# Thirteen edits to the order of an attention-plus-FFN kernel, among them the place of the last down product

## The chip, the cores and the metric

The kernel runs on one core of one Trainium2 chip, as one launch. The time is device time in microseconds (us), from the start of the program to its end. Five engines run their own instruction streams and wait for each other on semaphores: TensorE (PE; its weight loads are shown as PEld), VectorE (DVE), ScalarE (ACT), GpSimd (POOL) and SyncE (SP), which here only issues transfers. A wait stops all that stands behind it on the same engine.

## The reference

For four sequences (B = 4) of 256 tokens by 256 channels:

```python
x = x + attn(cond(x, side, side, w1, u1, cond_512), w_qkv, b_qkv, w_out, b_out)
x = x + ffn(cond(x, side, side, w2, u2, cond_512), W_up, W_gate, W_down)
# cond: ek = exp(min(k, 30)); a = a*decay + ek*v and b = b*decay + ek, scanned forward and backward over tokens
#       euk = exp(min(u + k, 30)); num = nf + nb - ek*v + euk*v; den = df + db - ek + euk
#       out = sigmoid(x) * num / max(den, 1e-8) * (0.8 + 0.2*tf);  tf = sigmoid(sum(cond_512))
# attn: 16 heads of width 16, causal softmax(q k^T / 4) v, then w_out
# ffn: ternary-quantised weights; (silu(x Wu^T) * (x Wg^T)) Wd^T, hidden width 1024
```

Each sequence is independent of the others; inside one, the second line needs the first line's x.

## The kernel before

A sequence is called a block here, b = 0 to 3. Channels lie on the 128 partitions (two tiles, CT = 2) and tokens along the free dimension. Work of neighbouring blocks is interleaved by hand: in the loop over b (lines 490, 821 and 1193, one per engine) an engine takes block b's attention, f = b - 1's FFN and the conditioning scans of b + 1 in an order that is simply the order of the code. Nothing is scheduled at run time.

**Conditioning.** `forward` and `backward` (lines 583, 593) are scans on DVE over `ek` (half 1) and `ek*v` (half 0), c = 0 for the attention's conditioning and c = 1 for the FFN's. DVE adds the extra term and the two directions, bounds the denominator, ACT takes its reciprocal by Ln and Exp (`first_reciprocal`), DVE refines it with two products and writes `wkv1` (`first_wkv`) or `wkv2` (`second_wkv`). POOL makes the products `ek*v` and `euk*v` (`values_of_keys`, `extra_products`); for block 0 DVE makes them itself (lines 785, 790). For later blocks the keys are bounded ahead of the exponential in `k_top` and `uk_top`, by POOL (`bound_keys`, `bound_sums`). There are three `ek` buffers for four blocks, so `key_exp(3)` overwrites block 0's keys and waits for all of block 0's scans of c = 1 (line 334).

**Attention.** PE projects queries and keys from `wkv1` into two PSUM tiles. ACT writes their high fp16 halves, DVE the low ones, and SP copies all of them into `stack` in a fixed order: key high, key low, query high, query low (lines 214 to 222). PE makes six score tiles, `scores(b, 0..5)`, DVE takes their row maxima, PE turns the maxima, ACT negates them (`minus_maxima`) and SP sends them into `stack`. Then PE makes six transposed score tiles (`score_t`), which alternate between two PSUM tiles, ACT exponentiates each (`exp_probs`) and PE multiplies them with the values (`weigh`). Row reciprocals, `normalize`, `project` and `residual` follow.

**FFN.** `ffn_input` on DVE makes the input `x2` and its fp16 high and low parts. For each of 8 hidden tiles PE does `up_gate(f, e)`, ACT `silu_up`, DVE `gate`. Two tiles form a group: its high half is cast by ACT (`high_hidden`), its low half is made by POOL (`low_hidden`), and PE adds the group's product with `down(f, g)`. For the last group, g = 3, DVE makes both halves (`last_halves`, line 747), and `down(f, 3)` stands ahead of `score_t(b, 2)` (line 1264). ACT holds one function table at a time: `log_and_exp()` loads the table for exponentials (line 329) after the last Silu of a block.

The last block's FFN has no attention beside it; its functions are named `tail_...`.

## Time and profile before

| what | value |
|---|---|
| runs shown | 181.08 and 181.7 us, median 181.39 |
| the profiled execution | 182.64 us, its span 180.9 us |
| mean granted TensorE clock | 0.981 |
| busy share of the span | DVE 87%, PE 82%, ACT 63%, PEld 54%, POOL 28% |
| block boundaries (start of the attention's residual on DVE) | 60.85, 98.79, 135.51 us for blocks 0, 1, 2 |

The span runs from the first to the last instruction; the profiled execution is 1.74 us longer than its span, for start and end. Busy shares are means over stages with different limits, so a stage has to be read for itself: which engine is idle there, and what ended its idle time. In the rows below a line of a timeline is: start in us, duration in us, engine, source line, operation, tile written <- tiles read, shapes, count, and in brackets the idle time before it and its releaser. Neighbouring instructions of one kind are merged.

### The profile page before, as it was taken

What the parts mean: (1) busy time and instruction counts of PE and PEld (TensorE: products, weight loads), DVE (VectorE), ACT (ScalarE), POOL (GpSimd) and SP (SyncE); (2) the same over time, 40 slices, a digit from 0 to 9 for tenths busy, and PEclk for the clock granted to TensorE, in tenths of its full rate; (3) what the DMA queues carried; (4) which work ended last, traced back from release to release, by engine and by line L of the source; (5) the groups of instructions that cost most, each with busy time, mean ns of one, the idle gap of its engine ahead of it and who ended that gap; (6) DMA issues with size and microseconds to landing.
All of it is one profiled execution on the core that took longest, in us unless ns stands there. A gap on an engine that the chain in (4) does not pass through costs nothing. (4 is left out here: it accounts for less than half of the span.)

```text
span 180.9 us, 3815 instructions
## 1 busy us (share of the span) xinstructions
PE 147.4 (82%) x1544; PEld 97.4 (54%) x1544; DVE 156.5 (87%) x262; ACT 114.6 (63%) x181; POOL 51.0 (28%) x49
## 2 busy tenths in 40 slices
PE   0009597973999899999899699997998999997991
PEld 0009383331348656764586357744764676785880
DVE  0799968999999979999998999999769999986672
ACT  2639766999777843589357534883583358885540
POOL 8700032999700059340000194400002223000000
PEclk9999789998799999999999999999999999999999
DMA  4999213000000400000132000000320000010001
GB/s 111 353 432 424 103 35 139 4 0 2 0 5 0 174 4 0 0 5 0 58 110 69 0 4 0 2 4 10 135 91 0 0 5 4 4 62 2 0 4 58
DMA packets 5706, 10.91 MB, mean 60 GB/s; under 512 B 760, under 2 KB 4024, under 8 KB 5304
## 3 DMA queue, kind: packets, MB, share of 16 engines
q1 hardware_dynamic: 5400, 10.52, 15.3%
q10 hardware_dynamic: 288, 0.14, 0.6%
q8 instruction: 12, 0.20, 0.4%
q14 instruction: 6, 0.05, 0.1%
HBM read 6.43 MB, written 1.05 MB: 41 GB/s over the span
## 5 line engine op out<-in xcount | busy, mean ns | idle before, releaser
L245 POOL TENSOR_TENSOR extra<-extra,k_t 128x512 f32<-128x512 f32 x7 | 8.9, 1268 | 84.2 <-DVE fwd L589 40.9
L676 DVE TENSOR_REDUCE row_max<-wide 128x4 f32<-128x1024 f32 (+1 forms) x24 | 28.7, 1213 | 0.6 <-PE wide L1039 0.6
L437 ACT ACTIVATE silu<-attn_ps,up_scale 128x256 f32<-128x256 f32 x24 | 11.2, 473 | 24.6 <-PE attn_ps L986 22.1
L399 ACT ACTIVATE probs<-wide 128x1024 f32<-128x1024 f32 x24 | 23.9, 1020 | 3.2 <-PE wide L1064 2.6
L589 DVE TENSOR_TENSOR_SCAN fwd<-decay,ek 128x256 f32<-128x256 f32 x32 | 21.1, 704 | 0.0
L601 DVE TENSOR_TENSOR_SCAN bwd<-ek,decay 128x255 f32<-128x255 f32 x32 | 21.0, 706 | 0.0
L270 POOL TENSOR_TENSOR hid_lo<-hid,hid_hi 128x512 f16<-128x512 f32 x9 | 12.4, 1380 | 14.3 <-ACT hid_hi L444 14.3
L1184 PE MATMUL wide<-ones 128*128 128x128 f32 x24 | 4.4, 362 | 14.0 <-DVE fwd L776 14.0
L986 PE MATMUL attn_ps<-x_lo,w_tern 128*128 128x256 f16 x96 | 13.9, 273 | 1.2 <-DVE x_lo L701 1.2
L986 PE MATMUL attn_ps<-x_hi,w_tern 128*128 128x256 f16 x96 | 14.3, 274 | 0.0
L1034 PE MATMUL wide<-mask_qk,identity_b 128*128 128x256 bf16 (+1 forms) x48 | 11.0, 311 | 3.6 <-DMA stack<-halves 1.9
L1086 PE MATMUL attn_ps<-probs,v_pad 128*32 128x256 f32 (+1 forms) x192 | 13.0, 344 | 0.7 <-ACT probs L399 0.6
L951 PE MATMUL turn_ps<-wkv,wqkv 128*128 128x256 f32 x32 | 9.6, 451 | 4.0 <-DVE wkv L647 4.0
L1086 PE MATMUL attn_ps<-probs,ones_pad 128*32 128x256 f32 (+1 forms) x192 | 12.7, 336 | 0.0
L744 DVE TENSOR_TENSOR hid<-silu,attn_ps 128x256 f32<-128x256 f32 x24 | 9.8, 409 | 2.5 <-ACT silu L437 2.3
L1184 PEld LDWEIGHTS wide<-ones 128*128 128x128 f32 x24 | 4.2, 275 | 13.9 <-issue 13.9
L263 POOL TENSOR_SCALAR uk_top<-k_t,vec 128x768 f32<-128x768 f32 (+1 forms) x4 | 10.9, 2735 | 0.4
L986 PEld LDWEIGHTS attn_ps<-x_lo,w_tern 128*128 128x128 f16 x96 | 9.2, 98 | 2.9 <-DVE x_lo L701 1.8
L1059 PE MATMUL wide<-mask_kq,identity_b 128*128 128x256 bf16 (+1 forms) x36 | 8.5, 319 | 2.2 <-DMA stack<-neg_max 2.2
L951 PEld LDWEIGHTS turn_ps<-wkv,wqkv 128*128 128x128 f32 x32 | 6.8, 225 | 6.4 <-DVE wkv L647 2.8
L986 PEld LDWEIGHTS attn_ps<-x_hi,w_tern 128*128 128x128 f16 x96 | 8.2, 98 | 3.6 <-issue 1.5
L1012 PE MATMUL acc_ps<-hid_lo,w_tern 128*128 128x256 f16 x64 | 9.7, 273 | 0.1
(144 smaller groups left out, 343.3 us busy)
## 6 DMA issues: line engine op xcount, KB each, us to landing
stack<-halves SPq DMA_DIRECT2D x24, 128.0 KB, 2.1
w_raw<-wup_d SPq DMA_DIRECT2D x1, 1024.0 KB, 11.4
w_raw<-wgate_d SPq DMA_DIRECT2D x1, 1024.0 KB, 13.1
w_raw<-wdown_d SPq DMA_DIRECT2D x1, 1024.0 KB, 15.0
out_d<-x_t SPq DMA_DIRECT2D x4, 256.0 KB, 2.3
wqkv<-wqkv_d SPq DMA_DIRECT2D x1, 768.0 KB, 7.2
k_t<-k_d SPq DMA_DIRECT2D x1, 768.0 KB, 8.5
x_t<-x_d SPq DMA_DIRECT2D x1, 768.0 KB, 9.9
```

The costliest lines, as they stand in the source:

```text
L263: nc.gpsimd.tensor_scalar(uk_top[c][:, :, ct * T:(ct + 1) * T], k_t[:, 2 - c:B, ct, :], vec[:, u:u + 1], CLAMP, ALU.add, ALU.min).then_inc ...
L270: nc.gpsimd.tensor_tensor(hid_lo[:, g % 2], hid[:, g % 2], hid_hi[:, g % 2], ALU.subtract).then_inc(hidlo_done, 1)
L399: nc.scalar.activation(probs[:, j, :], flat(wide[j % 2][:, :, :]), ACT.Exp, scale=SOFTMAX_SCALE).then_inc(prob_done, 1)
L437: nc.scalar.activation(silu[:, e % 2], up, ACT.Silu, scale=up_scale[:, 0:1]).then_inc(silu_done, 1)
L589: nc.vector.tensor_tensor_scan(fwd[c][:, half, ct * T:(ct + 1) * T], d, ek[b % 3][:, half, ct * T:(ct + 1) * T], 0.0, ALU.mult, ALU.add).t ...
L601: nc.vector.tensor_tensor_scan(bwd[c][:, half, at], ek[b % 3][:, half, after], d, 0.0, ALU.add, ALU.mult).then_inc(bwd_done[c], 1)
L676: nc.vector.tensor_reduce(out, src, AX.X, ALU.max).then_inc(max_done, 1)
L744: nc.vector.tensor_tensor(hid[:, g % 2, e % EG], silu[:, e % 2], gated, ALU.mult).then_inc(hid_done, 1)
L951: mm = nc.tensor.matmul(bank[:, et, :], wqkv[:, dt, at:at + P], wkv1[:, dt, :], start=(et == 0 and dt == 0), stop=(dt == CT - 1), skip_gro ...
L986: mm = nc.tensor.matmul(attn_ps[:, e % 2, w * T:(w + 1) * T], w_tern[w][:, at:at + P], half[:, dt, :], start=(w == 0 and dt == 0 and x == ...
L1034: nc.tensor.matmul(tile[:, a, :, width - P:width], identity_b[:, :], mask_qk[:, :].unsqueeze(1).broadcast_to([P, per, P]), start=True, sto ...
L1086: mm = nc.tensor.matmul(attn_ps[lo:lo + 32, what, ct * T + q0:(ct + 1) * T], left, prob[:, i % 2, i // 2, :], start=(j == 0), stop=(second ...
```

## The change

It is thirteen edits at once. None changes what is computed.

1. ACT issues the transfer of `cond_b` ahead of that of `vec`.
2. POOL instead of DVE makes block 0's two products, ahead of its masks; DVE computes only what `first_gate(0)` needs of `gain` and `decay` ahead of it, the rest behind.
3. PE runs three more filler products behind the refined reciprocal of block 0.
4. `bound_keys` and `bound_sums` move from POOL to DVE, around the low halves of block 0.
5. DVE's `forward(1, 0, 0)` moves behind `first_gate(1)`.
6. ACT takes `minus_maxima(0)` ahead of the second ternary cast; the third moves into block 1, ahead of its first Silu, and `key_exp(3)` moves behind `exp_probs(0, 3)`.
7. `ffn_input` makes `x2` once on DVE; ACT casts the high part (`high_input`), DVE the low one, with half of a forward scan between.
8. ACT casts the high half of the last hidden group (`high_hidden(f, 3)`), behind the table load; DVE makes only the low half, behind `bound_denominator`.
9. DVE's `forward(1, b, 1)` moves behind `first_wkv(b + 1)`.
10. PE takes `down(f, 3)` behind `weigh(b, 1)`, in the last block behind `tail_weigh(1)`.
11. In block 1 PE takes the first two up-and-gate products' high parts ahead of the scores.
12. ACT takes `first_reciprocal(1, b)` ahead of `high_halves(b + 1, 0)`.
13. The last block's last hidden group is split into its two tiles (`tail_halves`), and PE waits for each alone.

```diff
+            values_of_keys(0)
+            extra_products(0, 0)
...
-            bound_keys()
-            pool.wait_ge(vec_in, 16)
-            bound_sums(1)
-            bound_sums(0)
             values_of_keys(2)
...
+            def high_input(b):
+                for ct in range(CT):
+                    act.wait_ge(x2_done, 2 * b + ct + 1)
+                    nc.scalar.activation(x2_hi[:, ct, :], x2[:, ct * T:(ct + 1) * T],
+                                         ACT.Copy).then_inc(x2hi_done, 1)
...
-                nc.scalar.activation(hid_hi[:, g % 2], hid[:, g % 2], ACT.Copy).then_inc(hidhi_done, 1)
...
+                nc.scalar.activation(hid_hi[:, g % 2], hid[:, g % 2],
+                                     ACT.Copy).then_inc(hidhi_done if g < NG - 1 else last_hi, 1)
+
+            act.dma_start(cond_b[:, :, :], cond_d.partition_broadcast(P)).then_inc(cond_in, 16)
             act.dma_start(vec[:, :], vec_d).then_inc(vec_in, 16)
-            act.dma_start(cond_b[:, :, :], cond_d.partition_broadcast(P)).then_inc(cond_in, 16)
...
                     tanh_x1(f)
+                    high_input(f)
...
+                    if b == 1:
+                        ternary_weights(2)
                     for e in range(ET):
...
                     log_and_exp()
+                    high_hidden(f, NG - 1)
                     exp_probs(b, 0)
...
                     if more:
+                        first_reciprocal(1, b)
                         high_halves(b + 1, 0)
-                        first_reciprocal(1, b)
...
                     ternary_weights(0)
+                    minus_maxima(0)
                     ternary_weights(1)
                     key_exp(2)
-                    minus_maxima(0)
-                    ternary_weights(2)
-                    key_exp(3)
                     exp_probs(0, 0)
                     exp_probs(0, 1)
                     first_reciprocal(0, 1)
                     exp_probs(0, 2)
                     extra_exp(0, 2)
                     exp_probs(0, 3)
+                    key_exp(3)
                     exp_probs(0, 4)
...
+            def bound_sums(c, tiles=range(CT)):
+
+                for ct in tiles:
+                    u = V_U + 2 * c + ct
+                    nc.vector.tensor_scalar(uk_top[c][:, :, ct * T:(ct + 1) * T], k_t[:, 2 - c:B, ct, :],
+                                            vec[:, u:u + 1], CLAMP, ALU.add, ALU.min).then_inc(uk_top_done[c], 1)
+
...
-                    nc.vector.scalar_tensor_tensor(x2_hi[:, ct, :], x2[:, part], 1.0, wkv2[:, b, part],
-                                                   ALU.add, ALU.mult).then_inc(x2hi_done, 1)
+                    nc.vector.scalar_tensor_tensor(x2[:, part], x2[:, part], 1.0, wkv2[:, b, part],
+                                                   ALU.add, ALU.mult).then_inc(x2_done, 1)
+
+            def low_input(b):
                 dve.wait_ge(x2hi_done, 2 * b + 2)
-                nc.vector.scalar_tensor_tensor(x2[:, :], x2[:, :], 1.0, wkv2[:, b, :],
-                                               ALU.add, ALU.mult).then_inc(x2_done, 1)
-                dve.wait_ge(x2_done, b + 1)
                 nc.vector.tensor_tensor(flat(x2_lo[:, :, :]), x2[:, :], flat(x2_hi[:, :, :]),
                                         ALU.subtract).then_inc(x2lo_done, 1)
 
...
-            def last_halves(b):
-
...
+            def last_low(b):
+
+                dve.wait_ge(last_hi, b + 1)
                 dve.wait_ge(down_done, NG * b + 2)
-                nc.vector.tensor_copy(hid_hi[:, 1], hid[:, 1]).then_inc(last_hi, 1)
-                dve.wait_ge(last_hi, b + 1)
                 nc.vector.tensor_tensor(hid_lo[:, 1], hid[:, 1], hid_hi[:, 1], ALU.subtract).then_inc(last_lo, 1)
+
+            def tail_halves(e):
+
+                f, i = B - 1, e % EG
+                dve.wait_ge(hid_done, ET * f + e + 1)
+                dve.wait_ge(down_done, NG * f + 2)
+                nc.vector.tensor_copy(hid_hi[:, 1, i], hid[:, 1, i]).then_inc(last_hi, 1)
+                dve.wait_ge(last_hi, B + i)
+                nc.vector.tensor_tensor(hid_lo[:, 1, i], hid[:, 1, i], hid_hi[:, 1, i],
+                                        ALU.subtract).then_inc(last_lo, 1)
+
...
-                    dve.wait_ge(prod_done[0], b + 1)
+                    if not half:
+                        dve.wait_ge(prod_done[0], b + 1)
...
             clamp_keys(0)
-            dve.wait_ge(ek_done, 1)
-            nc.vector.tensor_tensor(ek[0][:, 0, :], ek[0][:, 1, :], flat(k_t[:, 0]), ALU.mult).then_inc(ekv_done, 1)
-            clamp_extra(0, 0)
             dve.wait_ge(cond_in, 16)
             nc.vector.tensor_reduce(tsum[:, :], cond_b[:, :, :], AX.X, ALU.add).then_inc(tsum_done, 1)
-            dve.wait_ge(ex_done[0], 1)
-            nc.vector.tensor_tensor(extra[0][:, 0, :], extra[0][:, 1, :], flat(k_t[:, 0]),
-                                    ALU.mult).then_inc(prod_done[0], 1)
+            clamp_extra(0, 0)
...
+            dve.wait_ge(half_done, 1)
+            dve.wait_ge(decayw_done, 1)
+            for i in range(2):
+                nc.vector.tensor_scalar(decay[:, i, :, 0], half_tf[:, :], decay_w[:, i:i + 1], None,
...
+            first_gate(0)
+
             nc.vector.tensor_scalar(gain[:, 1, :, 0], tf[:, :], -0.1 * X_SCALE, -0.4 * X_SCALE,
                                     ALU.mult, ALU.add).then_inc(gain_done, 1)
-            dve.wait_ge(half_done, 1)
-            dve.wait_ge(decayw_done, 1)
-            for i in range(4):
+            for i in range(2, 4):
...
             for half in (1, 0):
                 backward(1, 0, half)
+            bound_sums(0)
+            bound_sums(1, (0,))
             low_halves(0, 1)
             clamp_extra(0, 1)
             low_halves(0, 0)
-            for half in (1, 0):
-                forward(1, 0, half)
+            bound_sums(1, (1,))
+            bound_keys()
+            forward(1, 0, 1)
 
...
-                        forward(0, b + 1, 0)
+                        forward(0, b + 1, 0, (0,))
+                    low_input(f)
+                    if more:
+                        forward(0, b + 1, 0, (1,))
                     maxima(b, 0)
...
                     gate(f, 7)
-                    last_halves(f)
                     if more:
                         bound_denominator(0, b + 1)
+                    last_low(f)
+                    if more:
                         backward(1, b, 1)
                         backward(1, b, 0)
-                    forward(1, b, 1)
                     if more:
                         refine(0, b + 1)
                         gate_first(b + 1)
                         first_wkv(b + 1)
+                    forward(1, b, 1)
                     forward(1, b, 0)
                     if more:
...
                     dve.wait_ge(bo_total, 1)
                     nc.vector.tensor_tensor(bo_v[:, :], acc_ps[:, 1, 0:2], vec[:, V_BO:V_BO + 2],
                                             ALU.add).then_inc(bo_done, 1)
+                    forward(1, 0, 0)
                     add_extra(1, 0)
...
+            for e in range(ET):
+                g = e // EG
+                gate(f, e)
+                if e % EG == 0 and g:
+                    tail_low(g - 1)
+                if g == NG - 1:
+                    tail_halves(e)
...
                     for e in range(EG):
+                        if g == NG - 1 and b == B - 1:
+                            pe.wait_ge(last_hi if half is hid_hi else last_lo, B + e)
...
                 nc.tensor.matmul(wide[0][:, 0, 0:P], ones[:, :], ones[:, :], start=True, stop=True)
+            pe.wait_ge(recn_done[0], 1)
+            for _ in range(3):
+                nc.tensor.matmul(wide[0][:, 0, 0:P], ones[:, :], ones[:, :], start=True, stop=True)
             pe.wait_ge(wqkv_in, 16)
...
                         values(b)
+                    if b == 1:
+
+                        up_gate(f, 0, 0)
+                        up_gate(f, 1, 0)
                     scores(b, 0)
                     scores(b, 1)
-                    for part in range(2):
+                    for part in range(b == 1, 2):
                         up_gate(f, 0, part)
                         up_gate(f, 1, part)
...
                     down(f, 2, 1)
-                    down(f, 3)
                     for j in range(2, NT):
                         tail_score_t(j)
                         if j < NT - 1:
                             tail_weigh(j - 2)
+                        if j == 3:
+                            down(f, 3)
                     tail_project(0)
...
                 down(f, 2, 1)
-                down(f, 3)
                 score_t(b, 2)
                 weigh(b, 0)
                 score_t(b, 3)
                 weigh(b, 1)
+                down(f, 3)
                 score_t(b, 4)
```

Three places of the order. First ACT in block 0, where `neg_max` is written by `minus_maxima` and `ek<-k_top` is `key_exp(2)` and `key_exp(3)`; before:

```order
L480 ACTIVATE w_raw<-w_raw,w_inv 128x2048 x3
L487 ACTIVATE w_tern<-w_raw,round_neg 128x2048 x2
L338 ACTIVATE ek<-k_top 128x512
L395 ACTIVATE neg_max<-turn_ps 16x256
L487 ACTIVATE w_tern<-w_raw,round_neg 128x2048
L338 ACTIVATE ek<-k_top 128x512
L399 ACTIVATE probs<-wide 128x1024 x2
```

and now:

```order
L480 ACTIVATE w_tern<-w_raw,round_neg 128x2048
L381 ACTIVATE neg_max<-turn_ps 16x256
L480 ACTIVATE w_tern<-w_raw,round_neg 128x2048
L324 ACTIVATE ek<-k_top 128x512
L385 ACTIVATE probs<-wide 128x1024 x2
L342 ACTIVATE rec<-fwd 128x512
L344 ACTIVATE rec<-rec 128x512
L385 ACTIVATE probs<-wide 128x1024
L332 ACTIVATE extra<-uk_top 128x512
L385 ACTIVATE probs<-wide 128x1024
L324 ACTIVATE ek<-k_top 128x512
L385 ACTIVATE probs<-wide 128x1024
```

The negated maxima have one cast less ahead of them, the third cast is gone from here, and the fourth block's keys stand between the fourth and the fifth `probs`.

Second, DVE in blocks 1 and 2 behind the last `gate` (`hid<-silu,attn_ps`); before:

```order
L744 TENSOR_TENSOR hid<-silu,attn_ps 128x256
L751 CAST hid_hi<-hid 128x512
L753 TENSOR_TENSOR hid_lo<-hid,hid_hi 128x512
L618 TENSOR_SCALAR fwd<-fwd 128x512
L601 SCALAR_TENSOR_TENSOR bwd<-ek,decay 128x255 x4
L589 SCALAR_TENSOR_TENSOR fwd<-decay,ek 128x256 x2
L628 TENSOR_TENSOR err<-fwd,rec 128x512
```

and now:

```order
L751 TENSOR_TENSOR hid<-silu,attn_ps 128x256
L626 TENSOR_SCALAR fwd<-fwd 128x512
L758 TENSOR_TENSOR hid_lo<-hid,hid_hi 128x512
L609 SCALAR_TENSOR_TENSOR bwd<-ek,decay 128x255 x4
L636 TENSOR_TENSOR err<-fwd,rec 128x512
L641 SCALAR_TENSOR_TENSOR err<-err,rec 128x512
L647 TENSOR_TENSOR fwd<-fwd,sig_x 128x512
L655 SCALAR_TENSOR_TENSOR wkv<-fwd,gain,err 128x512
L597 SCALAR_TENSOR_TENSOR fwd<-decay,ek 128x256 x4
```

The cast is gone from DVE, and the two forward scans stand behind the write of `wkv`, with the other two.

Third, ACT at the same place, from the last Silu on:

```order
L429 ACTIVATE silu<-attn_ps,up_scale 128x256
L315 ACT_TABLE_LOAD
L436 ACTIVATE hid_hi<-hid 128x512
L385 ACTIVATE probs<-wide 128x1024 x2
```

The cast that DVE's `hid_lo` waits for stands behind a table load and ahead of the first `probs`.

## Rows read from the trace of the kernel before

**Rows 1.** The page: busy us, share of the span, instructions, by engine

```profile
PE 147.4 (82%) x1544; PEld 97.4 (54%) x1544; DVE 156.5 (87%) x262; ACT 114.6 (63%) x181; POOL 51.0 (28%) x49
```

**Rows 2.** The transfers view: issues, KB, us from issue to landing

```profile
cond_b<-cond_d ACTq DMA_DIRECT2D x1, 128.0 KB, 5.8
vec<-vec_d ACTq DMA_DIRECT2D x1, 8.0 KB, 4.3
```

**Rows 3.** Timeline of the first 10 us, DVE and ACT

```profile
7.85 0.20 ACT L457 ACTIVATE exp_t<-tsum 128x4 f32<-128x4 f32 x1 [1.21 <-DVE tsum L788]
8.97 0.61 DVE L804 TENSOR_SCALAR decay<-half_tf,decay_w 128x4 f32<-128x4 f32 x4
9.62 1.28 DVE L589 TENSOR_TENSOR_SCAN fwd<-decay,ek 128x256 f32<-128x256 f32 x2
```

**Rows 4.** Timeline of PE: the key projection of block 0

```profile
20.55 3.58 PE L951 MATMUL turn_ps<-wkv,wqkv 128*128 128x256 f32 x8 [2.21 <-DVE wkv L647]
```

**Rows 5.** A window of 1 us: busy PE, PEld, DVE, ACT, POOL; PEclk; DMA

```profile
21.00:22.00 1.00, 1.00 (x4) 0.73 (x4) 1.00 (x3) 0.50 (x2) 0.00 (x0) 0.50 0.03 8
```

**Rows 6.** Timeline, 20 to 52 us: DVE, POOL and SP

```profile
20.98 2.42 DVE L601 TENSOR_TENSOR_SCAN bwd<-ek,decay 128x255 f32<-128x255 f32 x4
25.03 0.88 DVE L661 SCALAR_TENSOR_TENSOR halves<-turn_ps,vec,halves 128x256 f16<-128x256 f32 x2 [1.63 <-ACT halves L379]
27.05 1.25 SPq L218 DMA_DIRECT2D stack<-halves  x2
38.29 1.92 DVE L589 TENSOR_TENSOR_SCAN fwd<-decay,ek 128x256 f32<-128x256 f32 x2
44.61 1.61 DVE L601 TENSOR_TENSOR_SCAN bwd<-ek,decay 128x255 f32<-128x255 f32 x2
47.56 1.65 DVE L628 TENSOR_TENSOR err<-fwd,rec 128x512 f32<-128x512 f32 x1
51.31 0.15 DVE L899 TENSOR_TENSOR bo_v<-acc_ps,vec 128x2 f32<-128x2 f32 x1
25.09 1.27 POOL L245 TENSOR_TENSOR extra<-extra,k_t 128x512 f32<-128x512 f32 x1 [17.20 <-ACT halves L379]
35.77 11.21 POOL L263 TENSOR_SCALAR uk_top<-k_t,vec 128x768 f32<-128x768 f32 x4
```

**Rows 7.** Groups by line and shape: busy us, mean ns | idle before

```profile
L618 DVE TENSOR_SCALAR fwd<-fwd 128x512 f32<-128x512 f32 x6 | 2.5, 424 | 0.1
L698 DVE SCALAR_TENSOR_TENSOR x<-x,wkv 128x512 f32<-128x512 f32 x3 | 2.1, 692 | 0.1
```

**Rows 8.** Timeline, block 0's probabilities: ACT and PE

```profile
40.67 0.36 ACT L395 ACTIVATE neg_max<-turn_ps 16x256 f16<-16x256 f32 x1
42.90 0.39 PE L1059 MATMUL wide<-mask_kq,identity_b 128*128 128x256 bf16 x2 [2.20 <-DMA stack<-neg_max]
51.40 1.03 ACT L399 ACTIVATE probs<-wide 128x1024 f32<-128x1024 f32 x1 [0.84 <-PE wide L1064]
55.36 2.00 PE L951 MATMUL turn_ps<-wkv,wqkv 128*128 128x256 f32 x8
```

**Rows 9.** Timeline of block 1 from the last Silu on: ACT, DVE, PE

```profile
78.37 1.28 ACT L329 ACT_TABLE_LOAD   x1
78.38 0.42 DVE L744 TENSOR_TENSOR hid<-silu,attn_ps 128x256 f32<-128x256 f32 x1 [0.19 <-ACT silu L437]
78.84 0.66 DVE L751 CAST hid_hi<-hid 128x512 f16<-128x512 f32 x1
80.74 0.39 PE L1059 MATMUL wide<-mask_kq,identity_b 128*128 128x256 bf16 x2
86.88 1.99 PE L951 MATMUL turn_ps<-wkv,wqkv 128*128 128x256 f32 x8 [0.90 <-DVE wkv L647]
96.02 0.68 DVE L680 TENSOR_TENSOR heads_t<-attn_ps,row_rec 128x512 f32<-128x512 f32 x1
```

**Rows 10.** Timeline of DVE: the first gate of block 1

```profile
67.38 0.42 DVE L744 TENSOR_TENSOR hid<-silu,attn_ps 128x256 f32<-128x256 f32 x1 [0.98 <-ACT silu L437]
```

45 lines of the change are left out of this document (19 added, 26 removed).

## The prediction

> **What bounds the kernel now.** I read the page's busy shares first, then the granted clock, then the timelines engine by engine around each edited line. DVE is busy 87% of the span and PE 82% [rows 1], so neither is the bound alone: the span is a chain of stages in each of which one of them, or ACT's fixed order, ends the last wait. What the reader should see in the rows: at the start ACT waits 1.21 us for a sum that stands behind a product on DVE [rows 3]; in block 0 PE's key projection takes 3.58 us at a granted clock of 0.50, the lower of the two levels, 1.2 GHz [rows 4, 5], against 2.00 for the same eight passes at the full clock [rows 8]; DVE instructions stretch while POOL works [rows 6]; and in block 1 DVE runs on without a gap behind the last `gate` while ACT loads a table [rows 9].
>
> The sum is made against the profiled execution, 182.64 us with a span of 180.9; that is 1.25 above the median of the runs shown, so a change of the span is carried over to the median, 181.39. A shift of an event is written with minus for earlier.
>
> **Start, edits 1 to 3.** DVE loses two products, and ACT's wait of 1.21 [rows 3]; without that wait ACT could have gone on at 6.64. But ACT's chain to `exp_t` begins with `vec`, which now stands behind `cond_b` on the same queue. `vec` took 4.3 us from issue, `cond_b` 5.8 [rows 2]. Earliest it lands 0.5 later than before, latest when `cond_b` lands today, 1.9 later. I take the middle, 1.2 later: `exp_t` starts at 6.64 + 0.8 = 7.45, since by my estimate ACT was still busy with the key exponential for 0.4 after `vec` had landed. From `exp_t` to the first scan are 1.77 us [rows 3], less two of the four decays (half of 0.61) and a `gain`: 1.4. The scan starts at 8.85, so **-0.8**; bounds -1.4 and 0. The three fillers shorten PE's idle time of 2.21 us ahead of the projection. The clock fell just behind that idle time [rows 4, 5]; kept up, the keys come 3.58 - 2.00 = 1.6 earlier. The other bound is 0.
>
> **DVE between the projection and the scores, edit 4.** That gain meets DVE. Its backward scans end at 23.40 and it then idles 1.63 [rows 6]. Now: 23.40 - 0.8, + 0.4 for the delayed decays and gain, + two bounds of 512 elements at 0.42 [rows 7] and one of 768, which I estimate at 0.54 from the same row: 24.4. POOL's product, 1.27 long, is released by the keys' high halves [rows 6], which now come while DVE is in its scans and bounds; before, it ran beside an instruction that reads PSUM. A meeting costs 0 to 1.1; I take 0.55. The low key halves start at 24.95 instead of 25.03. SP issues in fixed order, so the query's high halves follow behind the key's low ones: 24.95 + 0.85 + 0.6 = 26.4 instead of 27.05 [rows 6]. The scores come **-0.65**. With no meeting and the early `vec` it is -1.2; with two meetings it is +1.3.
>
> POOL's 11.21 us of bounds stretched DVE's scans at 38.29 by 0.66 (1.92 against some 1.26), at 44.61 by 0.37, and one more instruction of that stretch by as much; a POOL product took 0.96 out of `err` at 47.56 (1.65 against 0.69) [rows 6]. These 2.36 go, but the product for the third block now falls at about 41, between DVE's additions: +0.7. So `bo_v`, at 51.31, comes at 51.31 - 0.65 - 2.36 + 0.7 = 49.0.
>
> **A rule against it.** A DVE product stretched to 1.65 beside a POOL product, but beside four POOL instructions of some 2.8 each the scans lost only 0.4 to 0.7 apiece [rows 6]; so I price a meeting by rows, at half a POOL product. The Trainium skill, "SBUF — State Buffer", section "SBUF: two separate sides", says that the pair of ports which DVE and GpSimd share is an exclusive lock, held for the whole instruction, and the loser blocks fully. By that rule both of POOL's products ahead of the scores would cost up to their whole length; it is the second rival below. Its first half the trace bears out, its second not.
>
> **ACT in block 0, edits 5 and 6.** `neg_max` waited for casts and a key exponential, 40.67 [rows 8], though the maxima end at about 38.3. It now comes 1.9 earlier relative to them, and PE's idle time of 2.20 ahead of the transposed scores [rows 8] shrinks by that. This gain is then blocked: `key_exp(3)` waits for `forward(1, 0, 0)`, which moved behind `bo_v`: 49.0 + 0.1 + 1.26 = 50.35, then 0.55 for the exponential, so the fifth `probs` starts at 50.9 instead of 51.40 [rows 8]. The late next is the sixth, -0.7. PE sits idle for some 3 us ahead of it and its clock may fall again, price 0 to 1.6 as in rows 4; most of it would lie on two weighings, so I take 0.3. The key projection at 55.36 [rows 8] and with it block 0's residual come **-0.4**, bounds -2.0 and +2.5.
>
> **Block 1.** Edit 7 takes a 512-wide pass, 0.69 [rows 7], off DVE; the cast on ACT hides behind half a forward scan. But the first Silu of block 1 now waits for the third ternary cast, about 2 us on ACT, and the first `gate` already waited 0.98 for that Silu [rows 10]. The pass saved is lost there: **+0.15**, between -0.6 (edit 11 pays) and +0.6.
>
> Edits 8 to 10: the last `gate` ends at 78.80 and ACT's table load at 79.65 [rows 9]. The cast stands behind the load, so the high half is there at 80.25. DVE does its 0.42 bound, waits until then, some 1.05, and makes the low half; it saves 0.66 [rows 9] and pays 1.05, so the backward scans start 0.4 late. `wkv1` still comes some 0.7 early, since 1.26 of forward scans moved behind it. PE cannot use that: the cast delays the first `probs` by 0.55, so `score_t(b, 2)` comes at 81.25 instead of 80.74, and `down(f, 3)`, eight passes or 0.9, now stands between the second weighing and `score_t(b, 4)`, where it had filled a wait. The key projection starts at 87.3 instead of 86.88 [rows 9]. The second conditioning's denominator is late too, 0.4 + 0.1, and with it DVE's whole chain to `normalize`, from 96.02 to 96.6 [rows 9]: **+0.6**, bounds 0 and +1.
>
> **Blocks 2 and 3.** No ternary cast stands ahead of the first Silu there, so the pass of 0.69 counts, **-0.6** each. The same wait for the cast costs +0.1 in block 2, where DVE has no scans of a fifth block to do and idles, and +0.35 in block 3: the cast there cost DVE less, and everything to the end hangs on its scans. **Tail, edit 13:** an extra cast and subtraction for tile 6, a shorter pair for tile 7 and two passes fewer on PE: 0, within 0.3.
>
> **Sum:** -0.4 + 0.15 + 0.6 - 0.6 + 0.1 - 0.6 + 0.35 = -0.4. The profiled execution would be 182.2, the median **181.0 us**. A measurement of this kernel can tell about 2%, 3.6 us, from no change.
>
> **Rivals.**
> - *Every cover holds* (chance 0.20). `vec` lands early, no POOL product meets the bounds, PE's clock stays, the ternary cast and the last cast are hidden. The residual of block 0 comes -2.0, block 1 -0.6, block 2 -1.0, block 3 -0.6: -4.2, or 177.2. For it: DVE sheds some 5 us of work and 2.36 of stretching and is the busiest engine. Against it: the table load has a row, and so has what waits for it.
> - *DVE's bounds and POOL's products shut each other out ahead of the scores* (0.13). One mechanism: two products of 1.27 block DVE in full, the scores come +1.3 instead of -0.65, `forward(1, 0, 0)` ends at 52.3, `key_exp(3)` holds ACT, PE idles and its clock falls for the whole 1.6. The residual of block 0 is at -0.4 + 2.0 + 1.3 = +2.9, the time 184.3; if the bounds also run at the rate of the 0.69 pass instead of the 0.42 one, 185.2. It decides from low key halves later than about 25.9. For it: the 1.65 row; against: the scan rows.
> - *The moved down product and the late cast cost the same in every block* (0.15): +0.6 instead of +0.1 and +0.35, and the clock stays as forecast: 181.8.
>
> The forecast itself has 0.52. The range takes in the first rival's time and most of the second: **177.2 to 184.2**. Faster by over 2%: the better half of the first rival and a little of the forecast's spread, 0.16; slower by over 2%: the second rival's upper end, 0.08; within 2%: 0.76.
>
> **What would show it.** The first scan near 8.85; a granted clock of 1.0 at 20 to 24 us; low key halves near 25; `key_exp(3)` ending its wait with a forward scan, and PE idle some 3 us ahead of it; in blocks 1 to 3 DVE idle about 1 us ahead of `hid_lo`, released by ACT's cast; `score_t(b, 2)` 0.5 later relative to the last `gate`. Forecast and sum are wrong if DVE has no such wait, or if block 0 ends over 1.5 us from where I put it.

## The result and the profile after

The changed kernel takes **189.38 us** (median of 11 runs, 188.73 to 190.65) against 181.72 (10 runs beside it, 181.08 to 183.1): ratio 1.0415, 95% interval 1.0383 to 1.0447. It is 4.2% slower; the forecast was 181.0 and the range ended at 184.2. The profiled execution took 188.73 us, its span is 186.9 us, 6.0 more than before.

Runs of one kernel fall here into two groups some 1.5 us apart (the kernel before: 180.8 to 181.9 and 182.3 to 183.2, one at 184.0), so a difference of medians under 1.5 us is weak unless it holds group for group, and the traces, stretch by stretch, carry the finer readings. Medians leave out three executions that ran long, 488.8 us in e5 and 184.9 and 185.4 in e7.

The page of the changed kernel, busy by engine, answers [rows 1]. DVE's share falls from 87% to 83% because the span grew; its busy time is hardly less, 155.8 against 156.5:

```profile
PE 148.8 (80%) x1550; PEld 98.5 (53%) x1550; DVE 155.8 (83%) x261; ACT 118.1 (63%) x190; POOL 39.7 (21%) x46
```

The transfers view of the changed kernel answers [rows 2]; the load of block 0's keys is added:

```profile
k_t<-k_d SPq DMA_DIRECT2D x1, 256.0 KB, 5.6
cond_b<-cond_d ACTq DMA_DIRECT2D x1, 128.0 KB, 6.0
vec<-vec_d ACTq DMA_DIRECT2D x1, 8.0 KB, 7.2
```

In the kernel before that load took 4.1:

```profile
k_t<-k_d SPq DMA_DIRECT2D x1, 256.0 KB, 4.1
```

ACT's timelines have the issue of `vec`, before and then after:

```profile
0.71 0.40 ACTq L446 DMA_DIRECT2D vec<-vec_d  x1
1.17 0.46 ACTq L440 DMA_DIRECT2D vec<-vec_d  x1
```

From issue to landing `vec` takes 2.9 us longer, and it is issued 0.46 later, so it lands 3.4 later (8.37 instead of 5.01); the keys, on another queue, land 1.5 later. The timeline of the changed kernel, first 12 us, ACT, DVE and POOL, answers [rows 3]:

```profile
6.35 0.63 ACT L324 ACTIVATE ek<-k_t 128x512 f32<-128x512 f32 x1 [3.41 <-DMA k_t<-k_d]
8.38 0.91 ACT L336 ACTIVATE extra<-k_t,vec 128x256 f32<-128x256 f32 x2 [1.40 <-DMA vec<-vec_d]
9.52 0.19 ACT L450 ACTIVATE exp_t<-tsum 128x4 f32<-128x4 f32 x1
...
10.16 0.95 DVE L816 TENSOR_SCALAR half_tf<-tf 128x4 f32<-128x4 f32 x1
11.64 1.36 DVE L597 TENSOR_TENSOR_SCAN fwd<-decay,ek 128x256 f32<-128x256 f32 x2
...
9.82 1.27 POOL L245 TENSOR_TENSOR extra<-extra,k_t 128x512 f32<-128x512 f32 x1 [1.04 <-DVE extra L582]
```

The first scan starts at 11.64 instead of 9.62. In the kernel before, where POOL has no product there, DVE's `half_tf` takes 0.17 and not 0.95:

```profile
8.75 0.17 DVE L797 TENSOR_SCALAR half_tf<-tf 128x4 f32<-128x4 f32 x1
```

The same view at 22 to 33 us, DVE, POOL and SP, answers [rows 6]:

```profile
25.89 3.51 DVE L572 TENSOR_SCALAR uk_top<-k_t,vec 128x512 f32<-128x512 f32 x3
29.32 0.85 DVE L669 SCALAR_TENSOR_TENSOR halves<-turn_ps,vec,halves 128x256 f16<-128x256 f32 x2
...
25.57 1.47 POOL L245 TENSOR_TENSOR extra<-extra,k_t 128x512 f32<-128x512 f32 x1 [13.12 <-ACT halves L365]
27.29 1.56 POOL L239 TENSOR_TENSOR ek<-ek,k_t 128x512 f32<-128x512 f32 x1 [0.25 <-ACT halves L365]
...
30.20 0.53 SPq L222 DMA_DIRECT2D stack<-halves  x1
```

Three bounds take 3.51 us beside POOL's two products, and the low key halves start at 29.32 instead of 25.03; SP's low-half issue follows at 30.20. PE then idles 1.77 ahead of the scores and runs the first of them at half the clock (PE's timeline, and a window: busy PE, PEld, DVE, ACT, POOL; PEclk; DMA):

```profile
34.23 1.03 PE L1065 MATMUL wide<-mask_qk,identity_b 128*128 128x512 bf16 x2 [1.77 <-DMA stack<-halves]
...
35.00:36.00 1.00, 1.00 (x10) 0.47 (x10) 0.15 (x1) 1.00 (x2) 0.11 (x1) 0.50 0.00 0
```

DVE and ACT of the changed kernel, 54 to 58 us, answer [rows 8]: ACT stands in front of `key_exp(3)` for 2.76 us.

```profile
54.99 0.15 DVE L930 TENSOR_TENSOR bo_v<-acc_ps,vec 128x2 f32<-128x2 f32 x1
...
56.36 0.63 ACT L324 ACTIVATE ek<-k_top 128x512 f32<-128x512 f32 x1 [2.76 <-DVE fwd L597]
56.90 1.01 ACT L385 ACTIVATE probs<-wide 128x1024 f32<-128x1024 f32 x1
```

Block 1 behind the last `gate` answers [rows 9]: the cast stands behind the table load, DVE waits 0.83 for it, PE 1.25 for the first `probs`.

```profile
83.15 1.28 ACT L315 ACT_TABLE_LOAD   x1
84.44 0.63 ACT L436 ACTIVATE hid_hi<-hid 128x512 f16<-128x512 f32 x1
...
85.10 0.69 DVE L758 TENSOR_TENSOR hid_lo<-hid,hid_hi 128x512 f16<-128x512 f32 x1 [0.83 <-ACT hid_hi L436]
...
86.04 0.39 PE L1090 MATMUL wide<-mask_kq,identity_b 128*128 128x256 bf16 x2 [1.25 <-ACT probs L385]
```

One table for all kernels, from the timelines: start of block 0's residual on DVE, from there to block 1's, from there to block 2's, from there to the start of DVE's last instruction. The last column is from windows of 1 us up to block 0's residual: where TensorE's granted clock falls from 1.0 to 0.50 in the profiled execution.

| kernel | time, median us | block 0 | block 1 | block 2 | rest | clock at 0.50, us |
|---|---|---|---|---|---|---|
| before | 181.72 | 60.85 | 37.94 | 36.72 | 41.86 | 20 to 24, 44 to 48 |
| **after** | 189.38 | 65.89 | 38.35 | 36.24 | 42.59 | 34 to 38, 44 to 48 |
| e1 vec first | 187.33 | 64.60 | 38.37 | 36.24 | 42.59 | 31 to 39 |
| e2 bounds on POOL | 186.92 | 63.77 | 38.35 | 36.24 | 42.80 | 55 to 59 |
| e3 both | 185.08 | 60.91 | 38.36 | 36.24 | 42.78 | 37 to 42 |
| e4 down early | 188.58 | 67.87 | 38.36 | 35.62 | 42.18 | 32 to 40, 59 to 64 |
| e6 bounds behind (and e1) | 185.40 | 63.12 | 38.34 | 36.24 | 42.59 | 34 to 39, 55 to 59 |
| f1 products late (and e1) | 186.23 | 63.53 | 38.36 | 36.24 | 42.60 | 30 to 35, 41 to 45, 54 to 59 |
| e7 no hold (and e3) | 182.93 | 61.05 | 38.35 | 36.24 | 42.77 | 53 to 57 |
| e8 and down early | 181.30 | 60.93 | 38.35 | 35.61 | 42.40 | 53 to 57 |
| f2 and sixth first | 180.80 | 59.31 | 38.35 | 35.62 | 42.40 | 39 to 46 |
| f3 and low between | 181.09 | 59.17 | 38.35 | 35.92 | 42.37 | 37 to 42 |
| f4 low behind | 181.26 | 59.41 | 38.08 | 36.24 | 42.38 | none |
| **g3** f2 and halves on DVE | 179.28 | 59.16 | 37.83 | 35.05 | 41.82 | none |
| g1 before, cond first | 184.64 | 63.20 | 37.95 | 36.74 | 41.86 | 22 to 27, 46 to 51 |
| g2 before, bounds on DVE | 184.86 | 62.63 | 37.95 | 36.74 | 41.87 | 39 to 50 |

Of the 5.7 us between the two traces at DVE's last instruction, +5.0 arise in block 0, +0.4 in block 1, -0.5 in block 2, +0.7 in the rest. From block 1 on, the columns repeat within 0.03 from kernel to kernel where the edits are the same; block 0 carries the scatter, and in it the clock falls at other places from kernel to kernel.

### The profile page after: what moved, and what is told of

The parts are those of the page before. It is cut to its first block, busy times and chain, and to the rows that moved or that the text cites. A ratio compares the mean times of both kernels' runs of the same rounds, so it can differ in the third digit from the quotient of the medians.

```text
span 186.9 us, 3839 instructions
## 1 busy us (share of the span) xinstructions
PE 148.8 (80%) x1550; PEld 98.5 (53%) x1550; DVE 155.8 (83%) x261; ACT 118.1 (63%) x190; POOL 39.7 (21%) x46
## 3 DMA queue, kind: packets, MB, share of 16 engines
HBM read 6.43 MB, written 1.05 MB: 40 GB/s over the span
## 4 chain that ended last, share of the span: by engine, by line
PE 23%; DVE 18%; ACT 6%; issue 3%; DVEq 0%
DVE row_max L684 6%; PE acc_ps L1043 3%; PE wide L1195 3%; PE attn_ps L1117 3%; PE attn_ps L1015 3%; PE attn_ps L1207 2%; DVE hid L751 2%; DVE fwd L597 2%; PE attn_ps L1159 2%; ACT L315 1%; PE turn_ps L1172 1%; PE acc_ps L980 1%; PE turn_ps L980 1%; ACT probs L385 1%; PE wide L1090 1%
## 5 line engine op out<-in xcount | busy, mean ns | idle before, releaser
L245 POOL TENSOR_TENSOR extra<-extra,k_t 128x512 f32<-128x512 f32 x8 | 10.4, 1295 | 89.3 <-DVE fwd L597 45.3
L597 DVE TENSOR_TENSOR_SCAN fwd<-decay,ek 128x256 f32<-128x256 f32 x32 | 20.2, 674 | 0.0
L1215 PE MATMUL wide<-ones 128*128 128x128 f32 x24 | 5.0, 399 | 16.1 <-DVE fwd L800 16.1
L1065 PE MATMUL wide<-mask_qk,identity_b 128*128 128x256 bf16 (+1 forms) x48 | 11.9, 331 | 2.9 <-DMA stack<-halves 1.8
L1215 PEld LDWEIGHTS wide<-ones 128*128 128x128 f32 x24 | 4.8, 311 | 16.0 <-issue 16.0
L1117 PE MATMUL attn_ps<-probs,ones_pad 128*32 128x256 f32 (+1 forms) x192 | 12.2, 326 | 0.0
L1043 PE MATMUL acc_ps<-hid_hi,w_tern 128*128 128x256 f16 x64 | 9.8, 274 | 0.5 <-DVE hid_hi L765 0.5
L1070 PE MATMUL wide<-stack 63*128 63x128 f16 (+1 forms) x128 | 9.8, 256 | 0.0
L436 ACT ACTIVATE hid_hi<-hid 128x512 f16<-128x512 f32 x15 | 9.3, 623 | 0.4 <-DVE hid L751 0.4
```

What stands on the lines that cost most here:

```text
L245: nc.gpsimd.tensor_tensor(extra[c][:, 0, :], extra[c][:, 1, :], flat(k_t[:, b]), ALU.mult).then_inc(prod_done[c], 1)
L597: nc.vector.tensor_tensor_scan(fwd[c][:, half, ct * T:(ct + 1) * T], d, ek[b % 3][:, half, ct * T:(ct + 1) * T], 0.0, ALU.mult, ALU.add).t ...
L1043: mm = nc.tensor.matmul(acc_ps[:, dt, :], w_tern[2][:, at:at + P], half[:, g % 2, e, :], start=first, stop=(g == NG - 1 and e == EG - 1 an ...
L1065: nc.tensor.matmul(tile[:, a, :, width - P:width], identity_b[:, :], mask_qk[:, :].unsqueeze(1).broadcast_to([P, per, P]), start=True, sto ...
L1117: mm = nc.tensor.matmul(attn_ps[lo:lo + 32, what, ct * T + q0:(ct + 1) * T], left, prob[:, i % 2, i // 2, :], start=(j == 0), stop=(second ...
```

## The experiments

**e1, edit 1 undone.**

```diff
-            act.dma_start(cond_b[:, :, :], ...)
             act.dma_start(vec[:, :], vec_d).then_inc(vec_in, 16)
+            act.dma_start(cond_b[:, :, :], ...)
```

> The changed kernel with edit 1 alone undone: ACT issues vec ahead of cond_b. Theory T (order of transfers): the 128 KB broadcast ahead of vec is what made vec land 2.9 us later and k_t's first block 1.5 us later; undone, the key exponential starts again near 4.9 us, exp_t near 7.9, the first scan near 9.7 instead of 11.64 (POOL's product may still cost it some 0.3), and all of the 2.0 us reaches the end: about 187.2 against 189.4. Rival R1 (the start has slack further on: block 0's later waits, on the bounds and on SP's order, absorb it): the scan moves, the score tiles do not, 189.0 or more. Rival R2 (the two loads were slow for another reason than the order): nothing moves, 189.4.

Measured: 187.33, the first scan at 9.72, the keys' load back at 4.2 us and `vec` at 4.4. Theory T holds: 2.05 us. Its profiled trace shows 1.3 of it at block 0's residual. But the scan starts no earlier than before (9.62), though `exp_t` now starts at 7.43 instead of 7.85: DVE's `half_tf` takes 1.04 here, beside POOL's product. That product is edit 2's, and no run took it back.

**e2, edit 4 undone** (the two functions and their calls back on POOL, behind `extra_products(0, 1)`).

```diff
-            bound_sums(0)
-            bound_sums(1, (0,))
             low_halves(0, 1)
             clamp_extra(0, 1)
             low_halves(0, 0)
-            bound_sums(1, (1,))
-            bound_keys()
```

> The changed kernel with edit 4 alone undone: the five bounds of the later keys go back from DVE to POOL, behind extra_products(0, 1). Theory T (DVE's bounds ahead of the low halves, each shut out by or shutting out POOL's products, delay the low key half by 3.5 us behind its high half, with it SP's fixed order and the scores, and let TensorE's clock fall to 1.2 GHz for the scores): low key halves at 25.5 to 26 instead of 29.3, scores' maxima 3 us earlier, bo_v and the fifth probabilities some 2.5 to 3 us earlier, the time about 186.4. Rival R1 (the delay is only passed on: POOL's 11 us of bounds come ahead of values_of_keys(2) and the key exponentials again, and DVE meets POOL there instead): half of it is kept, about 188.0. Rival R2 (the weights' scale and with it the third score chain set the fifth probabilities, not the low halves): under 0.5 gained, 189.0.

Measured: 186.92. The low key halves start at 25.90 and the maxima 3.87 earlier, but `bo_v` only 3.18 and the residual 2.1 earlier, with the clock at 0.50 from 55 to 59 us, over the last weighings: between theory T and rival R1.

**e3, edits 1 and 4 undone.**

> Edits 1 and 4 both undone. If the two causes lie one behind the other on one chain, the gains add: 2.0 and 3.0, so 184.4, and what is left over the kernel before (181.7) are the +0.7 of the last stretch, the +0.4 of block 1, the -0.5 of block 2, and some 2 us in block 0 that are still without a name. If they overlap (one wait hides behind the other), both together give no more than the larger alone, about 186.4. If the other eleven edits are worth what was forecast of them, the time lies under the kernel before, at 181.

Measured: 185.08, so 4.30 against 2.05 + 2.46 = 4.51: within the scatter they add. `bo_v` is now at 50.01, 1.3 ahead of before, and yet the residual is at 60.91, as before. ACT's timeline of this kernel shows what stands between:

```profile
46.31 1.01 ACT L401 ACTIVATE probs<-wide 128x1024 f32<-128x1024 f32 x1
51.38 0.63 ACT L340 ACTIVATE ek<-k_top 128x512 f32<-128x512 f32 x1 [4.07 <-DVE fwd L601]
51.92 1.01 ACT L401 ACTIVATE probs<-wide 128x1024 f32<-128x1024 f32 x1
```

**e4, edit 10 undone**: `down(f, 3)` directly behind `down(f, 2, 1)` again, in the loop and in the last block.

```diff
                 down(f, 2, 1)
+                down(f, 3)
                 score_t(b, 2)
...
                 weigh(b, 1)
-                down(f, 3)
```

> The changed kernel with edit 10 alone undone: down(f, 3) stands again ahead of the third transposed score tile in every block, the late cast of edit 8 as it is. Theory T (the move is what makes the late cast harmless; with it undone TensorE waits for the cast behind the table load and for the low half): the third score tile waits some 1.2 us in each of blocks 1 and 2, 1.5 in the last, about 191.5 to 192.5. Rival R1 (the place is neutral within 0.3 a block, since TensorE has the same work in any order): 189.0 to 189.8. Rival R2 (the moved product is itself what costs +0.7 in the last stretch, where it stands between the score tiles and the tail's projections): 188.7.

Measured: 188.58, rival R2: theory T, that the move protects from the late cast, fell. In the trace: 0 in block 1, -0.62 in block 2, -0.41 in the rest (block 0, where nothing was edited, happened to be 2 us slower in this profiled execution). The medians' 0.8 would be weak alone. With the down product early PE's wait of 1.25 ahead of the third score tile is filled by it up to 0.33; in block 1 filling it gained nothing.

**e5 and f1, POOL's products held back** (with e1).

```diff
-            pool.wait_ge(hi_done[1], 1)
+            pool.wait_ge(lo_done[0], 1)
             extra_products(1, 0)
-            pool.wait_ge(hi_done[0], 1)
             values_of_keys(1)
```

> The changed kernel with vec first (as e1_vec_first, 187.3 us) and POOL's extra_products(1, 0) and values_of_keys(1) held back until the low halves of block 0's queries are made; DVE's bounds stand where the change put them. Theory L (a lock: where both engines want their common way into memory, one waits until the other's instruction is done): with POOL silent the three bounds ahead of the low halves take 0.47 + 0.47 + 0.73 = 1.7 us instead of 3.51, the low key half starts at 25.6 instead of 27.41, maxima 1.8 earlier, the time 185.5 to 186. Rival B (the bounds are simply that long on DVE, POOL beside them does not matter): 3.5 us again, 187.3. Rival S (the products, made later, meet the fourth bound and the scan instead and are paid there): low key half at 25.6 but the maxima only 0.5 to 1 earlier, 186.5.

> The same kernel as e5_products_late, for a trace of the stretch of the bounds (the one taken there was of an execution of 488.8 us and shows nothing of it). vec first, POOL's two products held back until block 0's low halves are made. If the two engines shut each other out: the three bounds ahead of the low halves take 0.47 + 0.47 + 0.73 = 1.7 us instead of 3.51, low key half at 25.6. If the bounds are that long by themselves: 3.5 us, low key half at 27.4. The products then stand beside the fourth and fifth bound and the scan; what DVE loses there is seen in the start of the maxima (33.94 in e1_vec_first): 32.1 if nothing, 33 or more if a meeting.

Measured: 186.43 in e5 (three executions), 186.23 in f1, the same kernel. DVE's and POOL's timelines of f1, 24 to 32 us:

```profile
24.12 1.52 DVE L571 TENSOR_SCALAR uk_top<-k_t,vec 128x512 f32<-128x512 f32 x3
25.55 0.86 DVE L668 SCALAR_TENSOR_TENSOR halves<-turn_ps,vec,halves 128x256 f16<-128x256 f32 x2
...
28.11 1.50 DVE L564 TENSOR_SCALAR k_top<-k_t 128x1024 f32<-128x1024 f32 x1
29.53 2.33 DVE L596 TENSOR_TENSOR_SCAN fwd<-decay,ek 128x256 f32<-128x256 f32 x2
...
27.62 1.44 POOL L245 TENSOR_TENSOR extra<-extra,k_t 128x512 f32<-128x512 f32 x1 [16.94 <-DVE halves L668]
29.02 1.71 POOL L239 TENSOR_TENSOR ek<-ek,k_t 128x512 f32<-128x512 f32 x1
```

Beside a silent POOL the three bounds take 1.52 us, not 3.51 as in e1; the meeting cost 1.99. It is then paid further on (`k_top` 1.50, where e6 shows 0.67; the scans 2.33 against 1.26), and `w_inv` comes at 31.94, as in e1 (31.90), the first maxima at 33.18 instead of 33.94. That is rival S: the two engines do hold each other up, and moving the products moves the meeting.

**e6, all five bounds behind the low halves** (with e1).

```diff
-            bound_sums(0)
-            bound_sums(1, (0,))
             low_halves(0, 1)
             clamp_extra(0, 1)
             low_halves(0, 0)
-            bound_sums(1, (1,))
+            bound_sums(0)
+            bound_sums(1)
             bound_keys()
```

> As e1_vec_first (187.3 us), but all of DVE's five bounds stand behind the low halves of keys and queries; POOL's products as in the change. If the place is what costs (the low halves wait for the bounds), the low key half starts near 24.1 instead of 27.41, maxima near 31, and the time is that of the bounds back on POOL, 185.1, or a little better, since POOL's 11 us of bounds are not there to be waited for: 184.6 to 185.3. If the engine is what costs (DVE has 3.1 us more work ahead of the maxima, wherever it stands), the maxima move by under 1 us and the time stays at 186.5 or more.

Measured: 185.40, level with e3 (185.08), where the bounds are on POOL. So the place costs, not the engine. The low key halves start at 23.97, 3.44 earlier than in e1: 1.99 is the meeting of f1, the rest the bounds themselves. e6 alone does not tell these two apart, since behind the low halves the bounds hardly meet the products (four `uk_top` bounds take 2.52).

**e7, the hold on ACT undone** (with e3).

```diff
                     key_exp(2)
+                    key_exp(3)
...
                     exp_probs(0, 3)
-                    key_exp(3)
```

and on DVE `forward(1, 0, 0)` ahead of the maxima again.

> As e3_both (edits 1 and 4 undone, 185.1 us), and of edits 5 and 6 what holds ACT is undone: key_exp(3) again behind key_exp(2), forward(1, 0, 0) again ahead of the maxima. Theory H (ACT, which stood idle for 4.07 us in front of key_exp(3) until forward(1, 0, 0) was done, held the fifth probabilities from 48.9 to 51.92 and so the next key projection): that projection starts at 51 to 52.5 instead of 55.42, and the time is about 182.1. Rival D (DVE pays the 1.3 us scan ahead of the maxima in full, and w_inv comes 1.2 later): the maxima start near 31, gain 1.5 to 2, 183.3. Rival N (PE's six score groups are late in any case and the hold lies beside them): under 0.5, 184.7 or more.

Measured: four executions at 182.0 to 182.3 and four at 183.6 to 183.7, where e3 has one at 183.66 and three at 185.05 to 185.75. Group for group 1.5 is gained, between theory H and rival D. The traces, one of either group, show nothing of it at the residual (60.91 and 61.05): e7's has the clock at 0.50 from 53 to 57 us. Rival D's reason does not hold: `w_inv` comes 1.2 later, as it says, but the maxima start at 30.19, where they were (30.18). ACT's next instruction in line took over most of the hold (ACT's timeline of e7):

```profile
46.32 1.92 ACT L401 ACTIVATE probs<-wide 128x1024 f32<-128x1024 f32 x2
51.33 0.63 ACT L348 ACTIVATE extra<-uk_top 128x512 f32<-128x512 f32 x1 [3.09 <-DVE fwd L619]
51.86 1.01 ACT L401 ACTIVATE probs<-wide 128x1024 f32<-128x1024 f32 x1
```

**e8, e7 and down early.**

> As e7_no_hold, and edit 10 undone too: down(f, 3) ahead of the third transposed score tile. In e4_down_early's trace this took nothing from block 1 (38.36 against 38.35), 0.62 from block 2 and 0.41 from the last stretch. If these add, the time is 1.0 below e7_no_hold, near 181.1, level with the kernel before or up to 0.6 below it. If the early product only helped because block 0 had delayed all else, nothing is gained: 182.1.

Measured: 181.30, near the 181.1 of the first case, and level with before (ratio 0.9993, 0.9945 to 1.0041). By the traces the move gives 0.63 in block 2 and 0.37 in the rest, and group for group it is the same 1.0: six executions at 180.9 to 181.3 and four at 182.5 to 183.0, against e7's groups.

**f2, the sixth probabilities first** (with e8). This order is new: both the kernel before and the changed one have `extra_exp(1, 1)` first.

```diff
-                    extra_exp(1, 1)
                     exp_probs(0, 5)
+                    extra_exp(1, 1)
```

> As e8_no_hold_down_early (181.3 us), and ACT takes exp_probs(0, 5) ahead of extra_exp(1, 1), on which it stood idle for 3.09 us in e7_no_hold (it waits there for DVE's add_extra(1, 0)). Theory H (a hold on ACT sets the sixth probabilities and so block 1's key projection): sixth probabilities at 49.5 to 50 instead of 51.86, TensorE's idle stretch of 2.6 us gone, key projection near 52 instead of 54.1 to 54.8; DVE had only 1.4 us idle from there to the residual, so the residual comes at 59.6 instead of 60.93 and the time is 180.0. Rival (DVE's chain of add_extra, sums and err sets the residual already): under 0.4 gained, 180.9 to 181.3.

Measured: 180.80; ratio to before 0.9939 (0.9915 to 0.9964). The twelve executions lie at 180.74 to 180.94, 0.3 below e8's lower group, and none is in an upper one. PE's wait of 2.61 us ahead of the last weighings is gone, as theory H has it; the sixth probabilities come at 50.95 instead of 51.74 (forecast 49.5 to 50). The residual is at 59.31 instead of 60.93, but most of these 1.6 us is the clock: e8's profiled execution, 182.56 us, is one of its upper group, and its key projection ran at 0.50. PE's timelines of e8 and then f2:

```profile
54.09 3.35 PE L980 MATMUL turn_ps<-wkv,wqkv 128*128 128x256 f32 x8
53.04 1.99 PE L980 MATMUL turn_ps<-wkv,wqkv 128*128 128x256 f32 x8
```

So 0.3 is the gain proper, nearer to the rival; the rest is that the slower outcome no longer came up.

**f3 and f4, a cover for DVE's wait for the late cast.** f3 puts `last_low(f)` between the two backward scans; f4 puts it behind both, with `forward(1, b, 1)` ahead of `refine` and the down product late in the loop.

```diff
-                    last_low(f)
                         backward(1, b, 1)
+                    last_low(f)
                         backward(1, b, 0)
```

> As f2_sixth_first, and DVE's last_low stands between the two backward scans of c = 1, so that the wait for ACT's late cast (0.83 us idle in block 1, 0.77 in block 2) is covered by 1.26 us of scan. Theory C (edit 8 is paid in that wait, and it is what block 1 lost): 0.5 to 0.8 a block gained in blocks 1 and 2, 178.6 to 179. Rival P (TensorE waits for the low half, now 0.45 later, with down(f, 3) in front of the third score tile, and gives the gain back): 179.8 to 180.2.

> As f2_sixth_first, but in blocks 1 and 2 the late place of down(f, 3) (edit 10) is used for what it allows: last_low stands behind both backward scans, forward(1, b, 1) ahead of the refinement again (edit 9 undone); in the last block down(f, 3) is early. Theory C: DVE's wait of 0.8 us is gone, TensorE does not wait for the low half (made at 21.2 us after the block's residual, needed at 23.5), 0.8 a block: 178.4 to 178.8, below f3_low_between. Rival Q (wkv1 of the next block, 1.3 us later by the scan ahead of it, delays the key projection): a gain of 0.5 at most over f2, 179.5.

Measured: 181.09 and 181.26, nothing gained, slower than any time forecast for them. In f3 PE waits 0.35 for the low half in block 1, as rival P has it, and block 2 is 0.30 longer. In f4 block 1 is 0.27 shorter, and block 2 gives 0.62 back, the price of the late down product in e4. DVE's timeline of f3 in block 1 has the reason: no wait at `hid_lo`, and the same wait two instructions on, for the reciprocal, which on ACT stands behind the cast and the first two `probs`.

```profile
78.65 0.66 DVE L762 TENSOR_TENSOR hid_lo<-hid,hid_hi 128x512 f16<-128x512 f32 x1
79.23 1.25 DVE L613 TENSOR_TENSOR_SCAN bwd<-ek,decay 128x255 f32<-128x255 f32 x2
81.39 0.69 DVE L640 TENSOR_TENSOR err<-fwd,rec 128x512 f32<-128x512 f32 x1 [0.90 <-ACT rec L360]
```

**g3, edit 8 undone for blocks 0 to 2** (with f2): DVE makes both halves, ahead of `bound_denominator`.

```diff
                     log_and_exp()
-                    high_hidden(f, NG - 1)
```

> As f2_sixth_first (180.8 us), with edit 8 undone in blocks 1 and 2: DVE makes both halves of the last hidden group, ahead of bound_denominator, and ACT casts nothing behind the table load. Theory E (the cast makes ACT's first probabilities and its reciprocal 0.28 to 0.6 later, and that is what block 1 lost, since covering DVE's wait for the cast only led it to wait 0.9 for the reciprocal): DVE's 0.83 idle goes against 0.66 of cast, the first probabilities come 0.6 earlier, block 1 takes 37.8 instead of 38.35 and block 2 35.3 instead of 35.62: 180.0. Rival F (block 1 lost by the third ternary cast ahead of its first Silu and by edit 9 or 11): block 1 still 38.2 or more, 180.7 to 181.0.

Measured: **179.28**, ratio to before 0.9863 (0.9815 to 0.9911). Theory E, and more than it asked: -0.52 in block 1, -0.57 in block 2, -0.58 in the rest. This is the version that beats both kernels; against before it is 1.4%, less than the 2% that the prediction took for the least that can be told, but the interval lies below 1 and all six executions (179.1 to 179.7) lie below every one of the kernel before. DVE's and ACT's timelines in block 1: DVE runs on without a gap, the probabilities follow the table load at once.

```profile
76.88 0.65 DVE L761 CAST hid_hi<-hid 128x512 f16<-128x512 f32 x1
77.56 0.69 DVE L763 TENSOR_TENSOR hid_lo<-hid,hid_hi 128x512 f16<-128x512 f32 x1
...
76.41 1.28 ACT L331 ACT_TABLE_LOAD   x1
77.70 1.94 ACT L401 ACTIVATE probs<-wide 128x1024 f32<-128x1024 f32 x2
```

**g1 and g2, edits 1 and 4 alone in the kernel before.**

> The kernel before with edit 1 alone: ACT issues cond_b ahead of vec. Theory T (the order of the two issues delays the other queue's first load of keys and vec itself, whatever else is changed): key exponential near 6.4 us instead of 4.88, first scan near 11.5 instead of 9.62, the time 183.5 to 183.8 against 181.7. Rival (the loss in the changed kernel came about only together with edit 2, POOL's products behind the late key exponential): first scan at 10.3 or earlier, under 0.7 lost.

> The kernel before with edit 4 alone: the five bounds on DVE, around the low halves of block 0. Here the high key halves come at 24.16 us (TensorE at 1.2 GHz, [rows 4]), so POOL's two products start behind them, at 25.1, while DVE is free for the bounds from 23.4. Theory M (the harm of edit 4 is its meeting with the products, and the meeting is there only because edit 3 made the keys early): the three bounds take 1.5 us beside a silent POOL and end at 24.9, low key halves at 25.1 (25.03 before), the later two bounds cost 1.4 ahead of the maxima, against POOL's 11 us gone: 181.5 to 182.5. Rival L (the low halves are late in any case, since one of the products shuts out the third bound): low key half 26 or later and the time 183.5 or more.

Measured, g1: 184.64, ratio 1.0146 (1.0084 to 1.0208); the keys' load takes 5.8 us, `vec` 7.4, the first scan starts at 12.07, the residual 2.35 later: theory T, and edit 2 has no part in it. Measured, g2: 184.86, ratio 1.0163 (1.0103 to 1.0223). The premise of theory M was not given: the granted clock stayed at 1.0 in this run without edit 3, the keys were early, and the products met the bounds; the low half and the time came out as rival L has them. DVE, POOL and PE of g2:

```profile
23.34 2.53 DVE L560 TENSOR_SCALAR uk_top<-k_t,vec 128x512 f32<-128x512 f32 x3
25.79 0.85 DVE L657 SCALAR_TENSOR_TENSOR halves<-turn_ps,vec,halves 128x256 f16<-128x256 f32 x2
...
23.48 1.44 POOL L245 TENSOR_TENSOR extra<-extra,k_t 128x512 f32<-128x512 f32 x1 [15.60 <-ACT halves L363]
...
20.56 1.97 PE L951 MATMUL turn_ps<-wkv,wqkv 128*128 128x256 f32 x8 [1.15 <-DVE wkv L643]
```

The low key half is 0.76 late, `w_inv` 1.03, and ACT, which scales the weights ahead of `neg_max`, carries that on: `neg_max` at 41.70 against 40.67. The residual is 1.8 late; how much of that is the clock, at 0.50 from 39 to 50 us, no run tells.

## Why the prediction was wrong

The forecast (0.52) and its range failed, almost wholly in block 0, put at -0.4 and measured at +5.0 in the trace. Three steps failed there: the bound on how late `vec` can land, half a product as the price of a meeting, and a clock at the scores that was not in the sum.

- **Start: -0.8 forecast, +2.0 measured.** The step that failed is "latest when `cond_b` lands today", 1.9 later for `vec`; it landed 3.4 later. And two terms are missing. The same swap made the keys' load on SP's queue, with which the whole chain begins, 1.5 us longer; I had priced only the queue the two transfers stand on. e1 and g1 show the swap at 1.92 and 2.45 to the first scan. And edit 2 was counted as DVE's gain alone: from `exp_t` to the first scan 1.4 were forecast and 2.1 measured, since `half_tf` took 0.95 instead of 0.17 while POOL made the product. `exp_t` itself came 2.1 later than forecast; together these are the 2.8 us by which the scan missed 8.85.
- **PE's clock at the keys: -1.6, right in form.** The projection took 1.97 (e1) instead of 3.58. But g2's run had the same without the fillers: in the profiled kernel before, the last 17 filler products ended at 18.3, in g2 at 19.4, and the clock fell only where PE then idled 2.21 and not 1.15 [rows 4, 5]. One trace had shown one of two outcomes, and the forecast took the 1.6 from the profiled execution and carried it in full to the median.
- **The bounds: low key halves at 24.95 forecast, 29.32 measured.** Of the 4.37 us 2.8 are the later start. The three bounds were priced at 1.4 and take 1.52 alone (f1); the meeting was priced at half a product, 0.55, and two meetings took 1.99. The "rule against it" was right. The Trainium skill, "SBUF — State Buffer", section "SBUF: two separate sides", calls the pair of ports an exclusive lock whose loser blocks fully; f1 against e1 nearly agrees, 1.0 us a meeting with a product of 1.27. My argument by the scans beside POOL's long bounds ([rows 6], 0.4 to 0.7 each) was taken from other instructions than those the term is about. The second rival, given 0.13, had this mechanism; its time of 184.3 to 185.2 lacked the late start. (A slip in the term's bounds: without a meeting and with the early `vec` its own numbers give -1.8 for the scores, not -1.2.)
- **The clock at the scores: nothing forecast, +1.4 measured.** From the end of the low query halves to the first forward scan of block 1 are 12.09 us, against 10.66 before and 10.65 in e2. PE idled 1.77 ahead of the scores and ran them at 0.50, and DVE's maxima waited for it. The sum had a price for the clock only at the sixth `probs`, where it stayed at 1.0.
- **POOL's bounds gone: -2.36 and +0.7 forecast, near.** The scans take 1.26 and 1.24, `err` 0.69, as forecast; the product for the third block took 0.94 out of DVE. From that first scan to `bo_v` are 11.61 us instead of 13.02.
- **The hold of `key_exp(3)`: right in kind, priced too low.** It ended its wait with a forward scan, as forecast. The fifth `probs` were put 1.9 behind `bo_v` and started 1.91 behind it. What I had set against it, the gain ahead of it, was not there; and lifting it (e7) brings 1.5, the next hold (f2) 0.3 more and the end of the upper group.
- **Block 1: +0.75 forecast, +0.41 measured.** The first `gate` comes 6.26 after the residual instead of 6.53, so the pass saved was not all lost; in block 2, which has no ternary cast, the gain is 0.85. No run took the ternary cast back. The late cast cost 0.52 (g3), near the +0.6. DVE's wait for it was put at 1.05 and measured 0.83.
- **Block 2: -0.5 forecast, -0.48 measured.** The balance was right by luck, its terms were not: the late cast costs 0.57 there and not 0.1, the moved down product 0.62 and not nothing, and what is left of the change brings 1.67 (36.72 to 35.05) and not 0.6.
- **Rest: -0.25 forecast, +0.73 measured.** The late cast costs 0.58 and the moved down product 0.4, where the cast had been put at 0.35 and the product at nothing. What these two leave is level with before, 41.82 against 41.86 in g3, and not the 0.6 that edit 7 was to bring. The third rival, given 0.15, had the cast right: 0.52, 0.57 and 0.58 are the same in every block.
- **The title's edit**, the down product behind the second weighing: 0 in block 1, +0.62 in block 2, +0.4 in the rest. It moved PE's filling work away from the wait that the late cast had opened; why this costs nothing in block 1, no run shows.

From 189.38 down to g3's 179.28 are 10.1 us: 4.3 for edits 1 and 4; then, group for group, 1.5 for the hold of `key_exp(3)`, 1.0 for the down product and 0.3 for f2's new order; 1.5 for the late cast. The last 1.5 is the upper group, which has three of four executions in e3, four of eight in e7, four of ten in e8 and none in f2. By the traces of e7 and e8 its mark is the clock at 0.50 over the last weighings and the key projection; one trace of each is all there is. What is left in g3 of the change, edits 2, 3, 7, 9, 11, 12, 13, the early `minus_maxima` and the later third ternary cast, makes it, together with f2's order, 1.4% faster than before. They were not told apart, and edit 2 has the cost named above. Open too is how much of the other differences in block 0 is the clock.

## What to carry to other kernels

Read the first transfers together: here a larger load put ahead on one queue delayed the small load behind it by 3.4 us and a load on another queue by 1.5, and all else began with these. Work moved to GpSimd can still hold DVE up (0.8 us at the start, 1.0 a meeting at the bounds). An instruction that waits for another engine holds all that stands behind it, so moving one costs what the next in line can give back, and lifting one hold shows the next; follow the line until the other engine is the bound. A wait with a cover laid over it (f3) gains nothing if the same late engine owes the next operand as well; take the work off that engine instead (g3).

## What the runs showed of the hardware

- **DVE and GpSimd shut each other out.** Three fp32 bounds: 1.52 us alone, 2.53 with one product beside them (g2), 3.51 with two; the products too stretched, from 1.27 to 1.47 and 1.56. In g2 bounds and product would take 1.52 + 1.27 = 2.79 us one behind the other and took 2.53. A DVE instruction on 4 elements (`half_tf`) took 0.95 beside a product, 0.17 without.
- **Transfers at the start.** The transfers view of the stretch 0 to 10 us, moved GB/s in 40 slices of 0.25 us, before and then after:

```profile
GB/s 0 0 0 0 0 0 16 66 100 151 276 288 191 135 274 168 140 199 172 115 115 266 275 344 365 422 397 442 467 418 442 418 467 418 393 418 393 442 393 418
```

```profile
GB/s 0 0 0 0 0 0 8 82 152 209 86 119 176 70 94 37 41 98 94 184 208 269 290 289 305 381 438 398 386 410 387 419 418 418 442 442 418 393 492 418
```

Between 2.5 and 4.75 us the kernel before moved 135 to 288, the changed one 37 to 176. e1, with the old order, moved 100 to 254, and g1, the kernel before with the new order alone, 41 to 193. The same bytes were asked for; only the order of two issues differs. The Trainium skill, "DMA: Bandwidth & Descriptors", section "Queues, rings and completion order", has each transfer engine take turns between queues packet by packet, which agrees with a swap on ACT's queue slowing SP's load by 1.5 us; why the rate itself falls no run here shows.
- **The clock at the start of a stage is not fixed.** At the same key projection it was 0.50 in the trace of before and 1.0 in g2, where nothing ahead of it had been edited; the idle time in front of it was 2.21 and 1.15 us. An idle time alone does not decide it: behind 2.6 us of idle PE ran at 0.50 in e7 and e8, and behind 3.11 us at the same place in e3 at 1.0.
